# A decoder layer on one core: one context load and the last queries moved ahead in the attention stage's opening, the expert choice cut in four, three multiplies put ahead of the first expert tile

### What does this kernel compute?

```python
x = _layernorm(x + _L0_attn_ref(x, ...))             # Mamba block: LoRA projections, conv, selective scan
x = _layernorm(x + _L0_xattn_ref(ctx, ctx, x, ...))  # 16 heads of depth 16, 361 context rows per sequence
x = _layernorm(x + _L0_ffn_ref(x, ...))              # 8 experts of width 1024, two for each token
...
# cross attention
logits = jnp.einsum('bhqd,bhkd->bhqk', qh, kh) / jnp.sqrt(DEPTH) + mask * -1e9
out = jnp.einsum('bhqk,bhkd->bhqd', jax.nn.softmax(logits, axis=-1), vh)
...
# choice of the experts
gates = jax.nn.softmax(logits, axis=-1)
idx1 = jnp.argmax(gates, axis=-1);  mask1 = jax.nn.one_hot(idx1, e)
idx2 = jnp.argmax(jnp.where(mask1 > 0, -jnp.inf, logits), axis=-1);  mask2 = jax.nn.one_hot(idx2, e)
denom = gate1 + gate2 + 1e-09
pos1 = sum((cumsum(mask1) - mask1) * mask1);  pos2 = the same for mask2, behind all first choices
xe = xe.at[idx1, pos1].add(xt * keep1).at[idx2, pos2].add(xt * keep2)
h = gelu(xe @ W1 + b1);  ye = h @ W2 + b2
out = ye[idx1, pos1] * w1 + ye[idx2, pos2] * w2
```

### What does the change do?

The load of the third context (sequence 2, into the first buffer) goes from the body of sequence 0 into the lead, ahead of the stores of the last queries. TensorE makes the last queries before it waits for the first scores' keys. TensorE's wait for the ten routing constants goes from the start of the stage to the counting. The choice of batches 0 and 1 is cut in four parts, spread over steps 1, 2 and 3 of one body and step 0 of the next; its comparison and its exponentials go one step ahead. In stage C TensorE waits for all scattered rows and multiplies a 128x256 tile three times into y_ps before it turns the first tile.

```diff
-    def choose(self, dve, i):
+    def choose(self, dve, i, parts=range(4)):
...
+        if 0 in parts:
+            dve.wait_ge(self.exp_done, i + 1)
+            self.link(dve, dve.tensor_reduce(gate[:, :, 0], e, AX_X, ALU.max))
+            self.link(dve, dve.tensor_tensor(work, e, over_e(gate[:, :, 0]), ALU.is_equal))
+            first_hot(0)
+        if 1 in parts:
+            self.link(dve, dve.tensor_scalar(work, self.mask[:, 0:n, 0], -3.0e38, None, ALU.mult))
+            self.link(dve, dve.tensor_tensor(lg, work, lg, ALU.add))
+            self.link(dve, dve.tensor_reduce(top, lg, AX_X, ALU.max))
+            self.link(dve, dve.tensor_tensor(work, lg, over_e(top), ALU.is_equal))
+        if 2 in parts:
+            first_hot(1)
+            dve.sem_inc(self.masked, 1)
+        if 3 in parts:
+            self.link(dve, dve.tensor_reduce(total, e, AX_X, ALU.add))
...
+            dve.reciprocal(self.inv[:, 0:n], denom).then_inc(self.inv_ready, 1)
...
+        pe.wait_ge(self.consts, 10)
         pe.wait_ge(self.masked, i + 1)
...
+                sp.wait_ge(misc_full, seq.use("V2")[0] + 1)
+                load_contexts(sp, dram, shared, ctx_loaded, 2, 0)
                 end.store_q(sp, QUADS - 1)
                 sp.wait_ge(q_stored, Q_STORES * QUADS)
...
-                if seq.makes(2):
+                if seq.makes(2) and not first(seq):
                     sp.wait_ge(misc_full, Seq(seq.it, seq.s - 1).use("V2")[0] + 1)
...
-                    if j == 2 and batch_at(seq, 0) is not None:
+                    if j == 1 and batch_at(seq, 0) is not None:
                         route.exponentials(act, batch_at(seq, 0))
...
                     finish_step(seq, j, before)
+                    if j == 0 and batch_at(seq, 0) is not None:
+                        Seq(seq.it, seq.s - 1).wait_freed(dve, "lg")
+                        route.compare(dve, batch_at(seq, 0))
                     if j == 1 and before:
                         normalise_o(seq)
                         i = batch_at(seq, 0)
                         if i is not None:
-                            Seq(seq.it, seq.s - 1).wait_freed(dve, "lg")
-                            route.compare(dve, i)
+                            route.choose(dve, i, (0,))
...
                     if j == 2 and before:
                         normalise(seq)
+                    if j == 2 and batch_at(seq, 0) is not None:
+                        route.choose(dve, batch_at(seq, 0), (1,))
...
                         if batch_at(seq, 0) is not None:
-                            route.choose(dve, batch_at(seq, 0))
+                            route.choose(dve, batch_at(seq, 0), (2,))
+                    if j == 0 and batch_at(seq, 1) is not None:
+                        route.choose(dve, batch_at(seq, 1), (3,))
...
-            pe.wait_ge(route.consts, 10)
...
                 last("x1T")
+                last("q")
                 first_scores(seq, 0)
-                last("q")
...
             pe.wait_ge(table_ready, 2)
+            pe.wait_ge(b_loaded, 32)
...
+            for k in range(RING):
+                pe.wait_ge(route.dispatched[k], 32 * len(range(k, SEQS, RING)))
+            for _ in range(3):
+                pe.matmul(y_ps[:, 0:D], ident[:], b2[:, 0], start=True, stop=True)
             turn_x(Tile(0, 0), 0)
```

More of the change, by code:

```diff
@@ L391, in first_hot @@
             self.link(dve, dve.tensor_tensor(self.mask[:, 0:n, k], rev, over_e(self.hot[:, 0:n, k]), ALU.is_equal))
[L393 to L406, removed]
@@ L407, in choose @@
-        self.link(dve, dve.tensor_tensor(denom, gate[:, :, 0], gate[:, :, 1], ALU.add))
-        self.link(dve, dve.tensor_tensor(denom, denom, total, ALU.add))
-        dve.reciprocal(self.inv[:, 0:n], denom).then_inc(self.inv_ready, 1)
+        if 0 in parts:
[3 more added lines that the diff above has]
+            first_hot(0)
@@ new lines, in choose @@
+        if 1 in parts:
[8 more added lines that the diff above has]
+            self.link(dve, dve.tensor_reduce(total, e, AX_X, ALU.add))
+            self.link(dve, dve.tensor_tensor(work, self.mask[:, 0:n, 1], e, ALU.mult))
+            self.link(dve, dve.tensor_reduce(gate[:, :, 1], work, AX_X, ALU.add))
+            self.link(dve, dve.tensor_scalar(total, total, 1e-9, None, ALU.mult))
+            self.link(dve, dve.tensor_tensor(denom, gate[:, :, 0], gate[:, :, 1], ALU.add))
+            self.link(dve, dve.tensor_tensor(denom, denom, total, ALU.add))
+            dve.reciprocal(self.inv[:, 0:n], denom).then_inc(self.inv_ready, 1)
```

### What does the profiler show before the change?

The page is one execution under the profiler, slowest core; times in us unless marked ns, Lnnn a source line. Parts: engine busy times, 40 slices in busy tenths (PEclk is TensorE's granted clock), DMA queues, the critical chain, the costliest instruction groups (busy, mean ns, idle before and its releaser), DMA issues. The chain is left out here.

```text
span 1185.5 us, 19051 instructions
## 1 busy us (share of the span) xinstructions
PE 961.0 (81%) x5744; PEld 660.1 (56%) x5745; DVE 765.5 (65%) x1632; ACT 546.8 (46%) x1402; POOL 530.7 (45%) x346
## 2 busy tenths in 40 slices
PE   6577768787876777669999898898772999999994
PEld 2233334343433433436666666666552999999982
DVE  4497989897999789438778878788854222222224
ACT  3457434753575264226655656456530223333224
POOL 0568887889789898100000000044044244433322
PEclk9699888998998988969879989799965999999997
DMA  3800353243206401356656656557716011111106
GB/s 102 285 14 4 111 208 98 65 176 136 84 13 222 121 0 56 120 202 212 217 161 189 227 170 212 196 163 226 257 29 213 23 38 42 36 36 36 36 27 171
DMA packets 96545, 146.21 MB, mean 123 GB/s; under 512 B 29092, under 2 KB 85816, under 8 KB 94312
## 3 DMA queue, kind: packets, MB, share of 16 engines
q1 hardware_dynamic: 85696, 131.81, 34.4%
q0 software_dynamic: 3584, 7.51, 1.9%
q10 hardware_dynamic: 7208, 6.21, 1.8%
HBM read 94.81 MB, written 50.69 MB: 123 GB/s over the span
## 5 line engine op out<-in xcount | busy, mean ns | idle before, releaser
L1105 PE MATMUL y_ps<-hb,ident 128*128 128x400 f32 x512 | 224.8, 577 | 111.1 <-POOL hb L729 101.2
L721 POOL TENSOR_TENSOR hb<-w,Bs 128x1600 f32<-128x1600 f32 x64 | 229.9, 3593 | 45.3 <-DVE w L1001 40.9
L1105 PEld LDWEIGHTS y_ps<-hb,ident 128*128 128x128 f32 x512 | 102.3, 213 | 220.2 <-POOL hb L729 137.8
L847 ACT ACTIVATE dA<-w,decay 128x400 f32<-128x400 f32 x256 | 141.9, 587 | 157.9 <-DVE hb L977 109.9
L1461 ACT ACTIVATE w<-w,nmx 100x361 f32<-100x361 f32 x256 | 150.7, 590 | 114.8 <-DVE nmx L1550 114.8
L729 POOL TENSOR_TENSOR hb<-hb,Cs 128x800 f32<-128x800 f32 x64 | 127.1, 1985 | 62.5 <-DVE hb L969 62.2
L1537 DVE CUSTOM_DVE_ANT_0 w<-s_ps,early 100x361 f32<-100x361 f32 x256 | 126.3, 530 | 42.2 <-PE s_ps L1692 38.4
L2046 ACT ACTIVATE hT<-hT_ps,b1c 128x128 f32<-128x128 f32 x256 | 69.7, 383 | 176.1 <-PE hT_ps L2204 176.1
L1416 POOL COPY early<-inv 100x256 f32<-100x256 f32 x16 | 6.4, 400 | 304.4 <-DVE inv L1558 304.4
L2204 PEld LDWEIGHTS hT_ps<-xTt,early 128*128 128x128 f32 x1024 | 122.0, 196 | 3.5 <-issue 1.9
L2204 PE MATMUL hT_ps<-xTt,early 128*128 128x128 f32 x1024 | 122.5, 279 | 1.3 <-DVE xTt L2120 1.3
(11 more groups left out here) (289 smaller groups left out, 1372.4 us busy)
## 6 DMA issues: line engine op xcount, KB each, us to landing
k_rows<-k_sb SPq DMA_DIRECT2D x128, 181.0 KB
k<-k_rows SPq DMA_DIRECT2D x16, 1448.0 KB, 6.5
Bs<-bc_rows SPq DMA_DIRECT2D x16, 800.0 KB, 4.8
Cs<-bc_rows SPq DMA_DIRECT2D x16, 800.0 KB, 7.0
w<-in_L_ffn_W SPq DMA_DIRECT2D x16, 512.0 KB
xe<-zeros SPq DMA_DIRECT2D x8, 935.2 KB
q<-q_rows SPq DMA_DIRECT2D x16, 400.0 KB, 6.1
early<-in_ctxT SPq DMA_DIRECT2D x16, 361.0 KB, 5.3
```

Source lines behind the costliest of these rows:

```text
L721: pool.tensor_tensor(hb[:, V % HB_RING:V % HB_RING + 2], du[:, q % 2, half(gp)].unsqueeze(1).to_broadcast(shape), Bs[:, n:n + 2].unsqueeze ...
L847: ins = act.activation(dA[V % 2][:, i * QT:(i + 1) * QT], delta[:, q % 2, g], ACT.Exp, scale=decay[:, g, n:n + 1])
L1105: ins = pe.matmul(y_ps[i][:, 0:QT], ident[:], hb[:, V % HB_RING, i], start=False, stop=(n == STATES - 1))
```

### What were the times without the change?

| what | us |
|---|---|
| time, median of 3 runs (lowest, highest) | 1173.77 (1172.4, 1182.21) |
| the profiled execution's own time | 1187.18 |
| its span | 1185.5 |
| TensorE busy, share of the span | 961.0 (81%) |
| VectorE busy, share of the span | 765.5 (65%) |
| mean granted TensorE clock, of full speed | 0.895 |
| first multiply of stage B begins at, and TensorE's idle time before it, ended by GpSimd's route_seen | 483.48, 3.49 |
| VectorE takes the first scores of sequence 0 at | 510.86 |
| first scores of sequence 1 begin at | 538.16 |

### Faster or slower?

New time over old: 0.9892, so faster.

| | before | changed |
|---|---|---|
| time, median of 20 runs each (us) | 1179.16 | 1168.28 |
| lowest to highest | 1172.09 to 1188.0 | 1158.07 to 1174.25 |
| the profiled execution's own time | 1187.18 | 1161.18 |
| its span | 1185.5 | 1159.5 |
| mean granted TensorE clock | 0.895 | 0.910 |

The ratio is 0.9892, 95% interval 0.9868 to 0.9915: 12.7 us less (10.0 to 15.6), against 23 forecast.

A forecast was written before the change was run, and what follows sets the result against it. Stage B was taken as bounded by TensorE wherever its loads are there. Opening 12, constants 1, choice 9 and stage C 1 sum to 23 us, all on the path: 1173.8 - 23 = 1151 us, range 1141 to 1162.

The forecast's parts named there:

- 12 + 1 for the opening: Opening of stage B: sequence 1's loads land near 526 against first scores at 538.16, 12 us; earlier start without constants, 1.
- 9 for the choice: Sequences 10 and 14: VectorE's choice in four parts of about 1 us hides most of TensorE's stop, 5 and 4 us.
- 1 for stage C: Start of stage C: three multiplies during the load bring the clock's rise sooner, 1 us.
- The two gains that it added up: Opening of stage B: queries filling the key wait, about 6.5 us, and sequence 0's third-context stall removed, 7 us.
- land as before some 5 us later: Lead of stage B: sequence 1's query stores begin near 506, take the same 7.30 us, then land some 5 us later.
- the constants 1: Start of stage B: starting earlier, without waiting for the routing constants, adds 1 us.
- The forecast's way to a slower kernel: Choice parts: six clock falls of 5 us instead of two, and opening waits on its stores; about 1185 us, slower 0.02.
- the 3.5 and 4.7 us that the forecast went by: TensorE idle times before half clock: 3.52 us behind sequence 14's choice, 4.72 us waiting for keys at stage B's opening.

### Why the direction was right and the size was not

The change makes the kernel 12.7 us faster (10.0 to 15.6), and the larger part of it comes from the choice: put in alone, the choice in four parts gave 9.9 us (5.7 to 14.2), the opening of stage B (the last queries made first, sequence 2's context loaded sooner, the constants waited for later) 4.4 (0.9 to 7.7). The forecast was 23 us: 12 + 1 for the opening, 9 for the choice and 1 for stage C. The opening's term of 13 was about three times too large, and that is the forecast's error. It went wrong at two steps: it let sequence 1's queries and keys land 12 us sooner, and it took everything behind sequence 1's first scores as unchanged.

**The choice: right.** The forecast said that VectorE's unbroken choice holds TensorE 3.5 us (4.18 in sequence 10, 3.52 in sequence 14) and leaves it at half clock behind, and that four parts would give back 9 of about 16 us in two places. With the choice in parts alone, the bodies of sequences 10 and 11 took 49.8 us instead of 53.5, those of 14 and 15 47.0 instead of 51.4, and the whole 9.9 us less. What is left was also named: the placing, still in one piece. It holds VectorE from 750.5 to 753.7 us in the changed kernel, TensorE stands 1.78 us behind it and then works at 0.54 of full clock for 7 us, where behind the whole choice it was 14.5 us at 0.50.

**The opening: the gain up to sequence 1 was over-sized.** The two gains that it added up did come: VectorE took sequence 0's first scores 7.3 us sooner, counted from the end of stage A (6.5 forecast), and the stall for sequence 2's context shrank from 7.64 to 1.17 us (7 forecast). But the forecast let the query stores, issued sooner, "land as before some 5 us later", and so the loads behind them near 526 us, which would bring sequence 1's first scores 12 us sooner, and the constants 1. Counted from the end of stage A, the stores' issue did begin 7 us sooner (22.6 us instead of 29.6), but the wait for their landing ended only 1.4 us sooner (40.2 instead of 41.6): they now queue behind the key stores, which in the kernel before had drained by the time the query stores began to move. The share of the DMA engines in tenths, 40 slices from 503 to 519 us, of the kernel before and then of the changed one, shows that pause and its absence:
```profile
DMA  4555555555555555555410044655455454555555
DMA  7995555555555555555554555555455555544211
```
While only stores run, in both kernels, about half the DMA engines' time is used, at 170 to 190 GB/s; a 1448 KB load put beside them did not hold them up. So a new wait of 3.6 us (4.8 with the opening alone) stood ahead of sequence 1, and its first scores came 8.9 us sooner (9.7 with the opening alone), not 13. The Trainium skill (DMA: Bandwidth & Descriptors, "Why a DMA increments its semaphore by 16 and not by 1") says that a transfer is spread over the largest number of engines, up to 16, that divides the slowest dimension on both sides. These stores lead with the 8 pairs of heads, so by that rule they use 8 of 16; the share of 0.5 agrees.

**The opening: what followed was left out.** Of what was gained, a third (in the changed kernel) to more than half (with the opening alone) was given back in sequence 1, which took 23.1 us in the changed kernel and 25.5 with the opening alone, instead of 20.1. The sum stopped at sequence 1's first scores and took the body behind them as unchanged. Two causes lie over each other there. The first is the clock: behind the new idle wait TensorE works at half clock for 9 to 16 us. The second is sequence 3's context, which SyncE issues behind eight key stores (7.57 us of issuing) and which lands only 59 to 61 us after the end of stage A, when a body at full clock has already come to it. Filling the wait with fifteen multiplies kept the clock at full up to there, and sequence 1 still took 25.2 us, 3.5 of them waiting for that context, with a fall of the clock behind. Loading that context ahead of the key stores left the clock low, and sequence 1 took 23.8 us. With both it took 20.1. These are one trace of each kernel. So sequence 2 began only 4 to 5 us sooner: 74.8 us after the end of stage A with the opening alone instead of 78.9 before, and 73.3 in the changed kernel instead of 78.0 with the choice in parts alone. That is what the kernel with the opening alone gained in all, 4.4 us. The forecast looked at no row behind sequence 1's first scores, so it had no term for either cause.

**Which part of the opening.** With the third context's load alone moved, the time did not change (ratio 1.0004, 0.9977 to 1.003): the stall of 7.6 us in sequence 0 went, and 3.94 us of waiting for the next context came in its place, and sequence 1 took 25.1 us instead of 20.1. The queries put first were not timed alone; that the gain needs them is argued from these two ratios, not shown.

**Stage C: a small term, too large.** The forecast gave 1 us for the clock rising sooner. The first 32 multiplies took 6.25 us instead of 6.62, so about 0.4 us; with the choice in parts alone, which leaves the three multiplies out, they took 6.54. The three multiplies were not run by themselves.

**The loss that was feared came in some traces.** The forecast's way to a slower kernel was that each of the four parts would stop TensorE long enough for the clock to fall. In the changed kernel TensorE stops for no more than 1.1 us at a time in the bodies of sequences 10 and 14, where the first three parts stand; the stops of 1.8 and 1.9 us in sequences 11 and 15 follow the unchanged placing, and the clock stays at 1.00 in the bodies of sequences 10 and 14. But of the seven traces with the choice in parts, two show the clock fall in sequence 14 behind the same stops, of 0.51 and 0.64 us (the second behind the second part of the choice), and there sequences 14 and 15 took 48.7 and 51.8 us instead of 47.0, the latter as long as with the choice whole. The 9.9 us are an average over such cases.

### What carries over to other kernels?

When a stall goes, ask when the next thing that the engine needs lands, and follow the DMA issues in order through at least one more body: here the third context's stall came back as the fourth's. Where stores are issued sooner behind other stores, price their landing by the rate at which the queue drains, not by the time from their issue. An idle wait has a second price, the stretch at half clock behind it, and a low clock can hide the next late load, so that taking away either cause alone shows little.

### What did the runs show of the hardware?

The clock fell behind idle times shorter than the 3.5 and 4.7 us that the forecast went by. In the changed kernel with eight multiplies in the wait it was at 0.50 from 526 us on, behind a wait of 2.62 us that ended at 524.26. In the changed kernel it fell behind 1.78 us of waiting that ended at 754.55, though TensorE had been busy all the time from 748 to 752. With fifteen multiplies it was at 0.50 from 838 to 841, behind stops of 0.51 and 0.64 us; in the changed kernel the same two stops, ahead of 823.33 and 824.69, were followed by no fall. Once down, it stayed down although TensorE was busy: in the kernel before it was at 0.50 from 761 to 775, with TensorE busy throughout. Executions of one kernel differ by up to 16 us, and in the traces the looped sequences differ with them: sequence 4's body takes 20.1 us in the profiled executions of nine kernels, and 24.5 us in that of before. A difference of two profiled executions can therefore be twice that of the medians, as here: 26 us against 10.9.
